# Weights carried in the rows of the samples, four slots of half the size, and one TensorE loop in place of a written-out program

## The chip, the cores and the metric

The kernel runs on one core of a Trainium2 chip. The metric is the device time of one execution in microseconds (us); lower is better. TensorE is called PE in the profile, its weight loads PEld, VectorE DVE, ScalarE ACT, GpSimd POOL, and SP is the engine that issues the transfers (DMAs) here. A transfer between HBM and the core's SBUF is carried by 16 DMA engines, each with a share of the rows.

## What is computed

A factorization machine with a small network on top scores 512 samples of 12500 features (float32 throughout):

```python
x_reg = input_data @ W_lin.T + b_lin                    # input_data is 512 x 12500
emb = input_data @ factors                              # factors is 12500 x 16
sum_squared = jnp.square(emb.sum(axis=1))
squared_sum = (jnp.square(input_data) @ jnp.square(factors)).sum(axis=1)
h = jax.nn.relu(emb @ W1.T + b1)                        # 16 -> 128
h = jax.nn.relu(h @ W2.T + b2)                          # 128 -> 64
dnn_out = h @ W3.T + b3
x = x_reg + 0.5 * (sum_squared - squared_sum)[:, None] + dnn_out
return (0.5 + jax.nn.sigmoid(x) * 5.0).squeeze()
```

The samples are 25.6 MB and are read once. Everything else is small.

## The kernel before

The input is transposed on the host, so that features lie on the 128 partitions and the 512 samples in the columns. The 12500 features make 98 chunks of 128 (the last has 84). For each chunk PE makes two products. The first, here the emb product, has 17 weight columns (16 factors and the linear weight) and adds to the PSUM bank `emb`. The second, the square product, multiplies the squared samples by one weight column `g`, which is -0.5 times the sum of the squared factors of each feature, and adds to the bank `sqs`. Four chunks at a time use the four 32-row quarters of a bank. Each float32 product is two MATMULs and two weight loads.

SP issues all transfers on one queue, in this order: `w`, the weights of all chunks (833 KB); `xs`, the chunk of 84 rows; ten groups `x` of eight chunks (2048 KB each) into a ring of four slots (`RING`); `par`, the small parameters, after the first group; then seven tail pieces `xt` of 4, 4, 2, 2, 2, 2 and 1 chunks, which have room of their own and wait for nothing. From the fifth group on SP waits for `groups_used`, which PE raises when the square products of a group are done.

When `w` has landed, DVE computes `fsq` and `g` of all chunks at once. For each group ACT squares the left half of the columns and DVE the right half; PE does the emb products as soon as the group has landed, and the square products when both halves are squared. The tail goes the same way in smaller pieces. The square products of its last three pieces go straight to the bank `fin` (the final sum of the scores), and `sqs` is copied out by DVE in the middle of the tail. After the last emb product ACT copies `emb` to SBUF in four quarters (128 samples each); PE makes `h1`, `sums` and `h2` from them; ACT and DVE share the ReLUs; PE adds all terms into `fin`; ACT takes the sigmoid, DVE scales it to `y`, SP stores it.

PE's program is written out: every product of every chunk is an instruction of its own.

Of the kernel before, what the change touches and what calls it, by code (L numbers as in the profile page):

```python
# [11 lines left out]
P = 128  # L25
B = 512
# [4 lines left out]
TILES = P // QUAD  # L31
HALF = B // 2
BLOCK = B // TILES
# [4 lines left out]
SHORT = CHUNKS - 1  # L38
GROUP = 2 * TILES
RING = 4  # L40
SLOTS = 2
GROUPS = 10
HEAD = GROUPS * GROUP
TAIL = (4, 4, 2, 2, 2, 2, 1)
DIRECT = len(TAIL) - 3
TAIL_CHUNKS = sum(TAIL)
assert HEAD + TAIL_CHUNKS == SHORT
# [5 lines left out]
C_B1 = C_W3 + 2  # L53
C_B2 = C_B1 + 1
C_BIAS = C_B2 + 1
C_LIN = C_BIAS + 1
# [4 lines left out]


def build(nc, weights, x_groups, x_tail, x_short, params, out):
    with ExitStack() as ctx:
# [9 lines left out]
        x = sb("x", [P, RING, GROUP * B])  # L74
        sq = sb("sq", [P, SLOTS, GROUP * B])
        xt = sb("xt", [P, TAIL_CHUNKS * B])
        sqt = sb("sqt", [P, TAIL_CHUNKS * B])
        xs = sb("xs", [P, B])
        sqs_of_short = sb("sqs_of_short", [P, B])
        w = sb("w", [P, CHUNKS, W])  # L80
        fsq = sb("fsq", [P, CHUNKS, E])
        g = sb("g", [P, CHUNKS])
        par = sb("par", [P, C_ALL])
        zeros = sb("zeros", [P, B], BF16)
# [5 lines left out]
        ones = sb("ones", [P, BLOCK])  # L90
# [10 lines left out]
        w_loaded = sem("w_loaded")  # L101
        loaded = [sem(f"loaded{r}") for r in range(RING)]
        tail_loaded = [sem(f"tail_loaded{t}") for t in range(len(TAIL))]
        par_loaded = sem("par_loaded")
        short_loaded = sem("short_loaded")
        zeros_set = sem("zeros_set")
        short_squared = sem("short_squared")
        groups_used = sem("groups_used")
        act_squared = sem("act_squared")
        dve_squared = sem("dve_squared")  # L110
        fsq_done = sem("fsq_done")
        g_done = sem("g_done")
        emb_done = sem("emb_done")
        sqs_done = sem("sqs_done")
        emb_copied = sem("emb_copied")
        sqs_copied = sem("sqs_copied")
        h1_done = sem("h1_done")
# [3 lines left out]
        ones_set = sem("ones_set")  # L121
# [6 lines left out]

        tail = [(t, sum(TAIL[:t]), n) for t, n in enumerate(TAIL)]

        def h1_of(q):

            return h1[q][:, 0:BLOCK], h1_sb[:, q * BLOCK:(q + 1) * BLOCK]
# [7 lines left out]
        b1 = par[:, C_B1:C_B1 + 1]  # L143
# [6 lines left out]
        @block.sync  # L150
        def _(sp):
            sp.dma_start(w[:, :, :], weights).then_inc(w_loaded, 16)  # L152
            sp.dma_start(xs[0:LAST_ROWS, :], x_short).then_inc(short_loaded, 16)  # L153
            for k in range(GROUPS):
                if k >= RING:
                    sp.wait_ge(groups_used, k - RING + 1)
                sp.dma_start(x[:, k % RING, :], x_groups[k]).then_inc(loaded[k % RING], 16)  # L157
                if k == 0:
                    sp.dma_start(par[:, :], params).then_inc(par_loaded, 16)  # L159
            for t, c, n in tail:  # L160
                sp.dma_start(xt[:, c * B:(c + n) * B], x_tail[:, c * B:(c + n) * B]).then_inc(tail_loaded[t], 16)
            sp.wait_ge(y_done, 1)
            sp.dma_start(out.rearrange("(q b) -> q b", b=BLOCK), y[::QUAD, :]).then_inc(stored, 16)
            sp.wait_ge(stored, 16)

        @block.gpsimd
        def _(pool):

            nc.gpsimd.memset(zeros[:, :], 0.0).then_inc(zeros_set, 1)  # L169
            nc.gpsimd.memset(ones[:, :], 1.0).then_inc(ones_set, 1)  # L170

        @block.scalar
        def _(act):

            nc.scalar.activation(warm[:, :], nc.const_aps.tensor(0.0, (P, 1), F32), ACT.Sigmoid)  # L175


            act.wait_ge(short_loaded, 16)
            nc.scalar.activation(sqs_of_short[0:LAST_ROWS, :], xs[0:LAST_ROWS, :], ACT.Square).then_inc(short_squared, 1)  # L179
            for k in range(GROUPS):  # L180
                act.wait_ge(loaded[k % RING], 16 * (k // RING + 1))
                if k >= SLOTS:
                    act.wait_ge(groups_used, k - SLOTS + 1)
                nc.scalar.activation(sq[:, k % SLOTS, 0:GROUP * B // 2], x[:, k % RING, 0:GROUP * B // 2],  # L184
                                     ACT.Square).then_inc(act_squared, 1)
            for t, c, n in tail:
                act.wait_ge(tail_loaded[t], 16)
                half = slice(c * B, c * B + n * HALF)
                nc.scalar.activation(sqt[:, half], xt[:, half], ACT.Square).then_inc(act_squared, 1)  # L189

            act.wait_ge(emb_done, 1)
            for q in range(TILES):
                cols = slice(q * BLOCK, (q + 1) * BLOCK)
                nc.scalar.copy(emb_sb[:, cols], emb[:, cols]).then_inc(emb_copied, 1)
            act.wait_ge(par_loaded, 16)

            for q in range(1, TILES, 2):
                act.wait_ge(h1_done, q + 1)
                src, dst = h1_of(q)
                nc.scalar.activation(dst, src, ACT.Relu, bias=b1).then_inc(h1_relu[q], 1)  # L200
            act.wait_ge(sums_done, 1)
            nc.scalar.activation(s2[:, :], sums[:, 0:BLOCK], ACT.Square).then_inc(s2_done, 1)
            for q in range(1, TILES, 2):
# [7 lines left out]
        def _(dve):  # L211
            def square(dst, src, done):
                nc.vector.tensor_tensor(dst, src, src, ALU.mult).then_inc(done, 1)  # L213

            dve.wait_ge(w_loaded, 16)
            nc.vector.scalar_tensor_tensor(out=fsq[:, :, :], in0=w[:, :, 0:E], scalar=-0.5, in1=w[:, :, 0:E],  # L216
                                           op0=ALU.mult, op1=ALU.mult).then_inc(fsq_done, 1)
            dve.wait_ge(fsq_done, 1)
            nc.vector.tensor_reduce(g[:, :], fsq[:, :, :], AX_X, ALU.add).then_inc(g_done, 1)  # L219

            for k in range(GROUPS):
                dve.wait_ge(loaded[k % RING], 16 * (k // RING + 1))
                if k >= SLOTS:
                    dve.wait_ge(groups_used, k - SLOTS + 1)
                square(sq[:, k % SLOTS, GROUP * B // 2:], x[:, k % RING, GROUP * B // 2:], dve_squared)
            for t, c, n in tail:
                dve.wait_ge(tail_loaded[t], 16)
                half = slice(c * B + n * HALF, (c + n) * B)
                square(sqt[:, half], xt[:, half], dve_squared)
                if t == DIRECT:  # L230
                    dve.wait_ge(sqs_done, 1)
                    nc.vector.tensor_copy(sqs_sb[:, :], sqs[:, :]).then_inc(sqs_copied, 1)
            dve.wait_ge(par_loaded, 16)

            def relu(tiles, b, done):
                src, dst = tiles
                nc.vector.tensor_scalar(dst, src, b, 0.0, ALU.add, ALU.max).then_inc(done, 1)  # L237


            for q in range(0, TILES, 2):  # L240
                dve.wait_ge(h1_done, q + 1)
                relu(h1_of(q), b1, h1_relu[q])
            for q in range(0, TILES, 2):
                dve.wait_ge(h2_done, q + 1)
                relu(h2_of(q), b2(q), h2_relu)
# [4 lines left out]
        def _(pe):  # L250
# [3 lines left out]
            pe.wait_ge(zeros_set, 1)  # L254

            for acc in (emb, sqs):
                for q in range(TILES):
                    nc.tensor.matmul(acc[QUAD * q:QUAD * (q + 1), :], zeros[:, 0:QUAD], zeros[:, :],  # L258
                                     start=True, stop=True)
# [3 lines left out]
            def products(acc, lhs, width, data, n):  # L263

                pieces = max(1, TILES // n)
                step = B // pieces
                for c in range(n):
                    for k in range(pieces):
                        q = QUAD * ((c * pieces + k) % TILES)
                        last = add(acc[q:q + width, k * step:(k + 1) * step], lhs(c),  # L270
                                   data[:, c * B + k * step:c * B + (k + 1) * step])
                return last

            def factors(first):
                return lambda c: w[:, first + c, :]

            def sums_of_squares(first):
                return lambda c: g[:, first + c:first + c + 1]

            pe.wait_ge(w_loaded, 16)  # L280
            pe.wait_ge(short_loaded, 16)
            add(emb[0:W, :], w[0:LAST_ROWS, SHORT, :], xs[0:LAST_ROWS, :])
            pe.wait_ge(g_done, 1)
            pe.wait_ge(short_squared, 1)
# [112 lines left out]
```

## Time and profile before

| | |
|---|---|
| time, median of 3 runs | 76.85 us (76.62 to 76.99) |
| the profiled execution | 76.86 us |
| its span, from the first to the last instruction | 75.1 us |
| bytes read from HBM | 26.56 MB |
| PE busy | 56.0 us, 75% of the span (526 MATMULs) |
| DVE busy | 34.2 us, 46% |
| ACT busy | 29.0 us, 39% |
| chain that ended last | DMA 61%, PE 22%, DVE 10%, SP's queue 3% |

A row of the timeline gives the start and the length of a run of like instructions, the engine, the line of the kernel, the operation, what it writes and reads, how many there are, and in brackets how long the engine was idle before and what released it. The time of one execution is the span plus a part that lies outside it, here 1.8 us.

### The profile page before, as it was taken

How to read it: one execution, taken by the hardware profiler on the slowest of the kernel's cores; microseconds unless marked ns; L12 is line 12 of the kernel's file. 1: busy time of each engine (PE TensorE's matmuls, PEld its weight loads, DVE VectorE, ACT ScalarE, POOL GpSimd, SP SyncE). 2: the span in 40 equal slices, each digit the busy share in tenths (PEclk: the TensorE clock that was granted, in tenths of full speed). 3: DMA queues.
4: the chain of work that ended last, by engine and by line, in shares of the span. 5: the costliest groups of instructions: out<-in, count | busy, mean ns of one | idle time of the engine just before them, and what ended most of it. 6: DMA issues, size and time to landing. Idle time of an engine off the chain costs nothing.

```text
span 75.1 us, 1196 instructions
## 1 busy us (share of the span) xinstructions
PE 56.0 (75%) x526; PEld 13.8 (18%) x526; DVE 34.2 (46%) x25; ACT 29.0 (39%) x30; POOL 0.9 (1%) x6
## 2 busy tenths in 40 slices
PE   3404599968967797359998679776986799999950
PEld 0000002201111011012121111111111132356720
DVE  0009909229066092056092380741915948565340
ACT  6103009028064090054090360721905737556640
POOL 4000000000000000000000000000000000000000
PEclk9999999999999999995699999999999999999998
DMA  2798999999999999999999999999999999810000
GB/s 32 273 423 359 428 449 436 419 419 419 419 419 428 445 445 419 463 419 419 419 419 436 419 419 410 419 428 428 428 423 419 402 408 408 311 47 0 9 0 1
DMA packets 2846, 26.63 MB, mean 355 GB/s; under 512 B 322, under 2 KB 454, under 8 KB 1306
## 3 DMA queue, kind: packets, MB, share of 16 engines
q1 hardware_dynamic: 2842, 26.56, 85.2%
q8 instruction: 4, 0.07, 0.4%
HBM read 26.56 MB, written 0.00 MB: 354 GB/s over the span
## 4 chain that ended last, share of the span: by engine, by line
DMA 61%; PE 22%; DVE 10%; SPq 3%; issue 1%; ACT 0%
DMA x<-x_groups 61%; PE sqs L252 11%; DVE sq L213 9%; PE emb L252 5%; PE fin L252 3%; PE h L342 1%; SPq L159 1%; SPq L153 1%; SPq L152 1%; PE emb L347 0%; SPq L157 0%; PE sums L252 0%; ACT sig L208 0%; DVE y L247 0%; PE h L347 0%
## 5 line engine op out<-in xcount | busy, mean ns | idle before, releaser
L213 DVE TENSOR_TENSOR sq<-x 128x2048 f32<-128x2048 f32 x10 | 22.9, 2293 | 27.2 <-DMA x<-x_groups 27.2
L184 ACT ACTIVATE sq<-x 128x2048 f32<-128x2048 f32 x10 | 19.2, 1917 | 32.8 <-DMA x<-x_groups 32.8
L252 PE MATMUL emb<-x,w 128*17 128x512 f32 x160 | 20.9, 643 | 6.4 <-DMA x<-x_groups 6.4
L252 PE MATMUL sqs<-sq,g 128*1 128x512 f32 x160 | 19.7, 611 | 3.8 <-DVE sq L213 3.8
L252 PEld LDWEIGHTS emb<-x,w 128*17 128x17 f32 x160 | 3.9, 100 | 23.4 <-DMA x<-x_groups 16.2
L252 PEld LDWEIGHTS sqs<-sq,g 128*1 128x1 f32 x160 | 3.7, 84 | 20.1 <-ACT sq L184 12.8
L213 DVE TENSOR_TENSOR sqt<-xt 128x512 f32<-128x512 f32 (+2 forms) x7 | 5.5, 804 | 2.7 <-DMA xt<-x_tail 2.6
L189 ACT ACTIVATE sqt<-xt 128x512 f32<-128x512 f32 (+2 forms) x7 | 5.1, 724 | 4.1 <-DMA xt<-x_tail 4.1
L252 PE MATMUL emb<-xs,w 84*17 84x512 f32 x2 | 1.9, 1036 | 4.0 <-DMA xs<-x_short 4.0
L252 PE MATMUL emb<-xt,w 128*17 128x256 f32 (+2 forms) x56 | 4.8, 425 | 0.0
L216 DVE SCALAR_TENSOR_TENSOR fsq<-w 128x1568 f32<-128x1568 f32 x1 | 1.8, 1793 | 5.8 <-DMA w<-weights 5.8
L252 PE MATMUL sqs<-sqt,g 128*1 128x512 f32 (+1 forms) x32 | 3.3, 486 | 0.0
L252 PE MATMUL sqs<-sqs_of_short,g 84*1 84x512 f32 x2 | 1.9, 1035 | 0.9 <-DVE g L219 0.9
L179 ACT ACTIVATE sqs_of_short<-xs 84x512 f32<-84x512 f32 x1 | 0.6, 632 | 4.3 <-DMA xs<-x_short 4.3
L252 PEld LDWEIGHTS emb<-xt,w 128*17 128x17 f32 x56 | 1.6, 98 | 1.9 <-issue 1.3
L219 DVE TENSOR_REDUCE g<-fsq 128x98 f32<-128x1568 f32 x1 | 1.8, 1786 | 0.0
L237 DVE TENSOR_SCALAR h_sb<-h,par 128x128 f32<-128x128 f32 (+1 forms) x3 | 1.0, 345 | 1.4 <-PE h L342 1.4
L258 PE MATMUL emb<-zeros 128*32 128x512 bf16 x4 | 0.6, 608 | 1.3 <-POOL zeros L169 1.3
L175 ACT ACT_TABLE_LOAD x1 | 1.3, 1283 | 0.7 <-PEq L391 0.7
L252 PE MATMUL fin<-sqt,g 128*1 128x128 f32 x40 | 1.5, 272 | 0.0
L342 PE MATMUL h<-emb_sb,par 128*128 128x128 f32 x8 | 1.2, 288 | 0.0
L252 PEld LDWEIGHTS sqs<-sqt,g 128*1 128x1 f32 x32 | 0.8, 84 | 1.7 <-issue 1.3
(43 smaller groups left out, 13.8 us busy)
## 6 DMA issues: line engine op xcount, KB each, us to landing
x<-x_groups SPq DMA_DIRECT2D x10, 2048.0 KB, 16.7
xt<-x_tail SPq DMA_DIRECT2D x2, 1024.0 KB, 18.3
xt<-x_tail SPq DMA_DIRECT2D x4, 512.0 KB, 21.3
w<-weights SPq DMA_DIRECT2D x1, 833.0 KB, 5.0
xt<-x_tail SPq DMA_DIRECT2D x1, 256.0 KB, 22.6
xs<-x_short SPq DMA_DIRECT2D x1, 168.0 KB
par<-params SPq DMA_DIRECT2D x1, 102.0 KB, 9.5
out<-y SPq DMA_DIRECT2D x1, 2.0 KB
```

The source lines that it names most:

```text
L152: sp.dma_start(w[:, :, :], weights).then_inc(w_loaded, 16)
L153: sp.dma_start(xs[0:LAST_ROWS, :], x_short).then_inc(short_loaded, 16)
L159: sp.dma_start(par[:, :], params).then_inc(par_loaded, 16)
L175: nc.scalar.activation(warm[:, :], nc.const_aps.tensor(0.0, (P, 1), F32), ACT.Sigmoid)
L184: nc.scalar.activation(sq[:, k % SLOTS, 0:GROUP * B // 2], x[:, k % RING, 0:GROUP * B // 2], ACT.Square).then_inc(act_squared, 1)
L189: nc.scalar.activation(sqt[:, half], xt[:, half], ACT.Square).then_inc(act_squared, 1)
L213: nc.vector.tensor_tensor(dst, src, src, ALU.mult).then_inc(done, 1)
L216: nc.vector.scalar_tensor_tensor(out=fsq[:, :, :], in0=w[:, :, 0:E], scalar=-0.5, in1=w[:, :, 0:E], op0=ALU.mult, op1=ALU.mult).then_inc(f ...
L219: nc.vector.tensor_reduce(g[:, :], fsq[:, :, :], AX_X, ALU.add).then_inc(g_done, 1)
L237: nc.vector.tensor_scalar(dst, src, b, 0.0, ALU.add, ALU.max).then_inc(done, 1)
L252: return nc.tensor.matmul(acc, weights, data, start=False, stop=True, skip_group_check=True)
L342: nc.tensor.matmul(h1_of(q)[0], par[:, C_W1:C_W1 + H1], emb_sb[:, q * BLOCK:(q + 1) * BLOCK], start=True, stop=True).then_inc(h1_done, 1)
```

## The change

The weights no longer come in a transfer of their own. On the host each group's row gets the weights of its chunks behind the samples: a row of a group is now four chunks of samples (8192 bytes) and 4 x 17 weights (272 bytes), 8464 bytes in all, 1058 KB per group. There are 24 groups of four chunks, through a ring of four slots, so a slot is half as large as before. The last two chunks (128 and 84 rows of 2116 bytes) have a transfer each. `par` is issued behind the fourth group.

DVE squares the factors of each group right before its half of the samples (`fsq`, 128x64), and the square products use these 16 columns as weights in place of the single column `g`; the sum over the 16 rows is taken at the end, by 16 ones in `par`. Only the last two chunks still reduce to `g`. SP reuses a slot when the emb products and both halves of the squares of its group are done; the square products no longer gate it, and the squares have four slots of their own in place of two.

PE's program is a loop of six laps over the four slots (`Fori`, with waits on a register), and behind it the two end chunks. In the order of PE's program the square products of the last group come ahead of the emb products of the two end chunks. The biases are written into spare rows of `emb` by the first matmul, so ReLUs of the first layer need no bias and the product with `ones` falls away. `sqs` is copied out after the loop, so its product with `par` stands in the final part.

```diff
+GROUP = TILES
+XW = GROUP * B
+ROW = XW + GROUP * W
 RING = 4
-SLOTS = 2
-GROUPS = 10
-TAIL = (4, 4, 2, 2, 2, 2, 1)
+LAPS = 6
+GROUPS = LAPS * RING
+ENDS = (P, LAST_ROWS)
+SQUARES = ((0, XW // 2), (XW // 2, XW))
...
-            sp.dma_start(w[:, :, :], weights).then_inc(w_loaded, 16)
-            sp.dma_start(xs[0:LAST_ROWS, :], x_short).then_inc(short_loaded, 16)
-            for k in range(GROUPS):
-                if k >= RING:
-                    sp.wait_ge(groups_used, k - RING + 1)
-                sp.dma_start(x[:, k % RING, :], x_groups[k]).then_inc(loaded[k % RING], 16)
-                if k == 0:
+            for n in range(GROUPS):
+                if n >= RING:
+                    sp.wait_ge(embedded, n - RING + 1)
+                    sp.wait_ge(act_squared, n - RING + 1)
+                    sp.wait_ge(dve_squared, n - RING + 1)
+                sp.dma_start(xw[:, n % RING, :], groups[n]).then_inc(loaded[n % RING], 16)
+                if n == RING - 1:
                     sp.dma_start(par[:, :], params).then_inc(par_loaded, 16)
-            for t, c, n in tail:
-                sp.dma_start(xt[:, c * B:(c + n) * B], x_tail[:, c * B:(c + n) * B]).then_inc(tail_loaded[t], 16)
+            for t, end in enumerate((end0, end1)):
+                sp.dma_start(xe[0:ENDS[t], t, :], end).then_inc(end_loaded[t], 16)
...
+            a, b = SQUARES[1]
+            for n in range(GROUPS):
+                r = n % RING
+                dve.wait_ge(loaded[r], 16 * (n // RING + 1))
+                if n >= RING:
+                    dve.wait_ge(squares_used, n - RING + 1)
+                slot = fsq[:, r, :].rearrange("p (c k) -> p c k", k=E)
+                factor_squares(slot, factors(r)).then_inc(fsq_done, 1)
+                square(sq[:, r, a:b], xw[:, r, a:b])
...
+            dve.wait_ge(squares_used, GROUPS)
+            nc.vector.tensor_copy(sqs_sb[:, :], sqs[:, :]).then_inc(sqs_copied, 1)
...
+            with pe.Fori(0, LAPS) as lap:
+                for r in range(RING):
+                    n = lap * RING + r
+                    pe.wait_ge(loaded[r], (lap + 1) * 16)
+                    emb_products(r).then_inc(embedded, 1)
+                    pe.wait_ge(act_squared, n + 1)
+                    pe.wait_ge(dve_squared, n + 1)
+                    square_products(r).then_inc(squares_used, 1)
...
+            for t, rows in enumerate(ENDS):
+                pe.wait_ge(end_loaded[t], 16)
+                by_quarters(emb, W, xe[:, t, B:B + W], xe[:, t, 0:B], rows).then_inc(embedded, 1)
...
+            end_squares(0, ENDS[0])
...
+            end_squares(1, ENDS[1])
             for q in range(TILES):
                 pe.wait_ge(h1_relu[q], 1)
...
+            pe.wait_ge(sqs_copied, 1)
+            row_product(fin, lambda q: column(C_SQ), quarters(sqs_sb))
             pe.wait_ge(s2_done, 1)
```

On SP's queue all transfers before the change stand so (from the first to the last, `x` a group, `xt` a tail piece):

```order
L152 DMA w<-weights 128x1666
L153 DMA xs<-x_short 84x512
L157 DMA x<-x_groups 128x4096
L159 DMA par<-params 128x204
L157 DMA x<-x_groups 128x4096 x3
L157 DMA x<-x_groups 128x4096 [waits groups_used] x6
L161 DMA xt<-x_tail 128x2048 x2
L161 DMA xt<-x_tail 128x1024 x4
L161 DMA xt<-x_tail 128x512
```

and after it so (`xw` a group with its weights, `xe` an end chunk):

```order
L135 DMA xw<-groups 128x2116 x4
L137 DMA par<-params 128x202
L135 DMA xw<-groups 128x2116 [waits dve_squared,act_squared,embedded] x20
L139 DMA xe<-end 128x529
L139 DMA xe<-end 84x529
```

The first transfer is now a whole group, and the waits of the ring cover 20 issues in place of 6. On PE, the part around the last transferred data stood so before, from the last two tail pieces to the second ReLU layer's products:

```order
L252 MATMUL fin<-sqs_sb,par 1x128 [waits sqs_copied]
L252 MATMUL fin<-sqs_sb,par 1x128 x3
L252 MATMUL emb<-xt,w 17x256 [waits tail_loaded5]
L252 MATMUL emb<-xt,w 17x256 x3
L252 MATMUL emb<-xt,w 17x128 [waits tail_loaded6]
L252 MATMUL emb<-xt,w 17x128 x3
L252 MATMUL fin<-sqt,g 1x128 [waits dve_squared,act_squared]
L252 MATMUL fin<-sqt,g 1x128 x7
L252 MATMUL fin<-sqt,g 1x128 [waits dve_squared,act_squared]
L252 MATMUL fin<-sqt,g 1x128 x3
L342 MATMUL h_0<-emb_sb,par 128x128 [waits emb_copied]
```

and after the change the same place, from the last slot of the loop's lap on, reads:

```order
L224 MATMUL emb<-xw 17x512 [waits loaded3]
L224 MATMUL emb<-xw 17x512 x3
L249 REGISTER_ALU
L224 MATMUL sqs<-sq,fsq 16x512 [waits dve_squared,act_squared]
L224 MATMUL sqs<-sq,fsq 16x512 x3
L244 REGISTER_ALU
L244 COMPARE_AND_BRANCH
L224 MATMUL emb<-xe 17x128 [waits end_loaded0]
L224 MATMUL emb<-xe 17x128 x3
L224 MATMUL emb<-xe 17x128 [waits end_loaded1]
L224 MATMUL emb<-xe 17x128 x3
```

A wait for DVE's and ACT's squares now stands ahead of the last emb products; before, the last emb products stood ahead of the last squares' products. Behind the quarters of `h1`, PE's order was this before:

```order
L252 MATMUL sums<-emb_sb,par 1x128 x4
L347 MATMUL emb<-h_sb,par 64x128 [waits h1_relu0]
L347 MATMUL emb<-h_sb,par 64x128 [waits h1_relu1]
L347 MATMUL h_0<-h_sb,par 64x128 [waits h1_relu2]
L347 MATMUL h_0<-h_sb,par 64x128 [waits h1_relu3]
L252 MATMUL fin<-emb_sb,par 1x128 x4
L252 MATMUL fin<-s,par 1x128 [waits s2_done]
L252 MATMUL fin<-s,par 1x128 x3
L252 MATMUL fin<-h_sb,par 1x128 [waits h2_relu]
L252 MATMUL fin<-h_sb,par 1x128 x3
```

and is now:

```order
L224 MATMUL sums<-emb_sb,par 1x128 x4
L224 MATMUL fin<-sqe,g 1x128 [waits g_done,dve_squared,act_squared]
L224 MATMUL fin<-sqe,g 1x128 x3
L291 MATMUL emb<-h_sb,par 64x128 [waits h1_relu0]
L291 MATMUL emb<-h_sb,par 64x128 [waits h1_relu1]
L291 MATMUL h_0<-h_sb,par 64x128 [waits h1_relu2]
L291 MATMUL h_0<-h_sb,par 64x128 [waits h1_relu3]
L224 MATMUL fin<-emb_sb,par 1x128 x4
L224 MATMUL fin<-sqs_sb,par 1x128 [waits sqs_copied]
L224 MATMUL fin<-sqs_sb,par 1x128 x3
L224 MATMUL fin<-s,par 1x128 [waits s2_done]
```

Two row products (four MATMULs in the order's count, eight in the trace's) moved in here: the square product of the second end chunk ahead of `h2`, and the one of `sqs_sb` behind `h2`. ACT now takes the ReLUs of quarters 2 and 3 of both layers, DVE those of quarters 0 and 1.

## Rows read from the trace of the kernel before

**Rows 1.** The page: the span in 40 slices; granted clock and DMA share in tenths.
```profile
PEclk9999999999999999995699999999999999999998
DMA  2798999999999999999999999999999999810000
```

**Rows 2.** DVE's timeline: fsq of all weights, groups 0, 1, 3, 4, 5 and 9, tail.
```profile
5.79 1.79 DVE L216 SCALAR_TENSOR_TENSOR fsq<-w 128x1568 f32<-128x1568 f32 x1 [5.79 <-DMA w<-weights]
...
11.33 2.29 DVE L213 TENSOR_TENSOR sq<-x 128x2048 f32<-128x2048 f32 x1 [1.93 <-DMA x<-x_groups]
16.50 2.29 DVE L213 TENSOR_TENSOR sq<-x 128x2048 f32<-128x2048 f32 x1 [2.87 <-DMA x<-x_groups]
...
26.28 2.29 DVE L213 TENSOR_TENSOR sq<-x 128x2048 f32<-128x2048 f32 x1 [2.61 <-DMA x<-x_groups]
32.74 2.29 DVE L213 TENSOR_TENSOR sq<-x 128x2048 f32<-128x2048 f32 x1 [4.16 <-DMA x<-x_groups]
37.64 2.29 DVE L213 TENSOR_TENSOR sq<-x 128x2048 f32<-128x2048 f32 x1 [2.61 <-DMA x<-x_groups]
...
57.25 2.29 DVE L213 TENSOR_TENSOR sq<-x 128x2048 f32<-128x2048 f32 x1 [2.62 <-DMA x<-x_groups]
59.73 1.23 DVE L213 TENSOR_TENSOR sqt<-xt 128x1024 f32<-128x1024 f32 x1 [0.19 <-DMA xt<-x_tail]
62.21 1.98 DVE L213 TENSOR_TENSOR sqt<-xt 128x1024 f32<-128x1024 f32 x2 [1.26 <-DMA xt<-x_tail]
...
67.64 1.02 DVE L213 TENSOR_TENSOR sqt<-xt 128x512 f32<-128x512 f32 x2
```

**Rows 3.** DMA queues from 26 to 33 us: packets, MB, share of 16 engines.
```profile
q8 instruction: 1, 0.02, 1.0%
```

**Rows 4.** The page, its third part: the same queues over the whole span.
```profile
q8 instruction: 4, 0.07, 0.4%
```

**Rows 5.** PE's timeline, from the last group's squares to the end.
```profile
59.69 1.90 PE L252 MATMUL sqs<-sq,g 128*1 128x512 f32 x16 [0.51 <-DVE sq L213]
...
61.62 1.04 PE L252 MATMUL emb<-xt,w 128*17 128x512 f32 x8
62.48 1.04 PE L252 MATMUL sqs<-sqt,g 128*1 128x512 f32 x8
...
67.99 0.83 PE L252 MATMUL emb<-xt,w 128*17 128x256 f32 x16
68.64 0.84 PE L252 MATMUL fin<-sqt,g 128*1 128x128 f32 x24
...
70.82 0.44 PE L347 MATMUL emb<-h_sb,par 128*64 128x128 f32 x4
71.09 0.39 PE L347 MATMUL h<-h_sb,par 128*64 128x128 f32 x4
71.41 0.40 PE L252 MATMUL fin<-emb_sb,par 128*1 128x128 f32 x8
71.63 0.40 PE L252 MATMUL fin<-s,par 128*1 128x128 f32 x8
72.01 0.40 PE L252 MATMUL fin<-h_sb,par 128*1 128x128 f32 x8
```

**Rows 6.** ACT's timeline: the copies of emb, then the last ReLU.
```profile
68.89 0.77 ACT L194 COPY emb_sb<-emb 128x128 f32<-128x128 f32 x4 [0.60 <-PE emb L252]
...
71.60 0.35 ACT L206 ACTIVATE h_sb<-h,par 64x128 f32<-64x128 f32 x1
```

**Rows 7.** DVE's groups by form: elements and mean ns of one instruction.
```profile
L213 DVE TENSOR_TENSOR sqt<-xt 128x1024 f32<-128x1024 f32 x2 | 2.5, 1226 | 1.4 <-DMA xt<-x_tail 1.4
...
L216 DVE SCALAR_TENSOR_TENSOR fsq<-w 128x1568 f32<-128x1568 f32 x1 | 1.8, 1793 | 5.8 <-DMA w<-weights 5.8
...
L213 DVE TENSOR_TENSOR sqt<-xt 128x256 f32<-128x256 f32 x1 | 0.4, 418 | 0.0
```

**Rows 8.** Windows: busy time (x count) of PE, PEld, DVE, ACT, POOL; PEclk, DMA.
```profile
37.00:57.00 20.00, 16.12 (x140) 3.04 (x132) 9.17 (x4) 7.66 (x4) 0.00 (x0) 1.00 1.00 421
```

More of the change, by code:

```diff
@@ L60, with build @@
 C_ALL = C_HALF + TILES
-def build(nc, weights, x_groups, x_tail, x_short, params, out):
+ONE_LIN, ONE = 30, 31
+def build(nc, groups, end0, end1, params, out):
     with ExitStack() as ctx:
@@ L127, in build, with factors, quarter @@
         stored = sem("stored")
-        tail = [(t, sum(TAIL[:t]), n) for t, n in enumerate(TAIL)]
-        def h1_of(q):
-            return h1[q][:, 0:BLOCK], h1_sb[:, q * BLOCK:(q + 1) * BLOCK]
+        def factors(r):
+            return xw[:, r, XW:ROW].rearrange("p (c k) -> p c k", k=W)[:, :, 0:E]
+        def quarter(q):
+            return slice(q * BLOCK, (q + 1) * BLOCK)
         def h2_of(q):
@@ L175, in _ @@
             nc.scalar.activation(warm[:, :], nc.const_aps.tensor(0.0, (P, 1), F32), ACT.Sigmoid)
[L178 to L191, printed above, removed]
+            a, b = SQUARES[0]
+            for n in range(GROUPS):
+                r = n % RING
+                act.wait_ge(loaded[r], 16 * (n // RING + 1))
+                if n >= RING:
+                    act.wait_ge(squares_used, n - RING + 1)
+                nc.scalar.activation(sq[:, r, a:b], xw[:, r, a:b], ACT.Square).then_inc(act_squared, 1)
@@ L192, in _ @@
+            for t, rows in enumerate(ENDS):
+                act.wait_ge(end_loaded[t], 16)
+                nc.scalar.activation(sqe[0:rows, t, 0:HALF], xe[0:rows, t, 0:HALF], ACT.Square).then_inc(act_squared, 1)
+            act.wait_ge(embedded, GROUPS + 2)
             for q in range(TILES):
[L193 to L197, printed above, removed]
+                nc.scalar.copy(emb_sb[:, quarter(q)], emb[:, quarter(q)]).then_inc(emb_copied[q], 1)
@@ L204, in _ @@
+            for q in (2, 3):
                 act.wait_ge(h2_done, q + 1)
@@ L211, in _ @@
         def _(dve):
[L212 to L232, printed above, removed]
@@ L233, in _, with factor_squares @@
-            dve.wait_ge(par_loaded, 16)
[L235 to L243, printed above, removed]
+            def factor_squares(dst, f):
+                return nc.vector.scalar_tensor_tensor(out=dst, in0=f, scalar=-0.5, in1=f, op0=ALU.mult, op1=ALU.mult)
@@ new lines, in _ @@
+            for t, rows in enumerate(ENDS):
+                dve.wait_ge(end_loaded[t], 16)
+                factor_squares(fsqe[0:rows, t, :], xe[0:rows, t, B:B + E]).then_inc(fsq_done, 1)
+                square(sqe[0:rows, t, HALF:B], xe[0:rows, t, HALF:B])
+                dve.wait_ge(fsq_done, GROUPS + t + 1)
+                nc.vector.tensor_reduce(g[0:rows, t:t + 1], fsqe[0:rows, t, :],
+                                        AX_X, ALU.add).then_inc(g_done, 1)
+            dve.wait_ge(squares_used, GROUPS)
@@ L274, in factors @@
[L274 to L284, printed above, removed]
-            add(sqs[0:1, :], g[0:LAST_ROWS, SHORT:SHORT + 1], sqs_of_short[0:LAST_ROWS, :])
@@ L286, in _, with emb_products @@
-            for k in range(GROUPS):
-                pe.wait_ge(loaded[k % RING], 16 * (k // RING + 1))
-                products(emb, factors(k * GROUP), W, x[:, k % RING, :], GROUP)
-                pe.wait_ge(act_squared, k + 1)
-                pe.wait_ge(dve_squared, k + 1)
-                products(sqs, sums_of_squares(k * GROUP), 1, sq[:, k % SLOTS, :], GROUP).then_inc(groups_used, 1)
-            def row_product(acc, column, data):
+            def emb_products(r):
+                for c in range(GROUP):
+                    last = add(emb[QUAD * c:QUAD * c + W, :], xw[:, r, XW + c * W:XW + (c + 1) * W],
+                               xw[:, r, c * B:(c + 1) * B])
+                return last
@@ new lines, in square_products @@
+            def square_products(r):
+                for c in range(GROUP):
+                    last = add(sqs[QUAD * c:QUAD * c + E, :], fsq[:, r, c * E:(c + 1) * E],
+                               sq[:, r, c * B:(c + 1) * B])
+                return last
+            with pe.Fori(0, LAPS) as lap:
[6 more added lines that the diff above has]
+                    square_products(r).then_inc(squares_used, 1)
@@ L295, in row_product, with column, by_quarters @@
+            def column(c):
+                return par[:, c:c + 1]
+            def by_quarters(acc, width, weights, data, rows=P):
                 for q in range(TILES):
-                    last = add(acc[QUAD * q:QUAD * q + 1, 0:BLOCK], column(q), data(q))
+                    last = add(acc[QUAD * q:QUAD * q + width, quarter(q)], weights[0:rows, :], data[0:rows, quarter(q)])
                 return last
-            def par_column(c):
-                return par[:, c:c + 1]
-            def block_of(t):
-                return lambda q: t[:, q * BLOCK:(q + 1) * BLOCK]
@@ L305, in tail_products, with row_product, quarters @@
-            def tail_products(t):
-                _, c, n = tail[t]
-                pe.wait_ge(tail_loaded[t], 16)
-                return products(emb, factors(HEAD + c), W, xt[:, c * B:(c + n) * B], n)
-            def tail_square_products(t):
-                _, c, n = tail[t]
+            def row_product(acc, weights, data):
+                for q in range(TILES):
+                    last = add(acc[QUAD * q:QUAD * q + 1, 0:BLOCK], weights(q), data(q))
+                return last
+            def quarters(t):
+                return lambda q: t[:, quarter(q)]
@@ L312, in tail_square_products, with end_squares @@
+            for t, rows in enumerate(ENDS):
+                pe.wait_ge(end_loaded[t], 16)
+                by_quarters(emb, W, xe[:, t, B:B + W], xe[:, t, 0:B], rows).then_inc(embedded, 1)
+            def end_squares(t, rows):
                 pe.wait_ge(act_squared, GROUPS + t + 1)
                 pe.wait_ge(dve_squared, GROUPS + t + 1)
[L314 to L319 removed]
```

156 lines of the change are left out of this document (63 added, 93 removed).

## The prediction

> **What bounds the kernel now.** The page's slices come first [rows 1]: from about 7 to 63 us the DMA engines stand at 9 tenths in every slice, while PE, the busiest other engine, has 75% of the span. The bytes set the pace up to the tail. DVE's timeline then gives the price of the bytes, since DVE starts on a group the moment it has landed [rows 2]: group 5 lands 4.90 us after group 4, two tail pieces of 1024 KB land 2.48 us apart. So one KB costs (4.90 - 2.48) / 1024 = 0.00236 us, and a transfer a fixed 0.06 us besides. One interval is longer: group 4 lands at 32.74, 6.46 us after group 3, 1.56 us late, and all later landings keep that lateness. Exactly in that stretch the queue that loads instructions has a packet on the DMA engines [rows 3], one of four in the span [rows 4]; a landing waits for the slowest of 16 engines, so one engine held up is enough. That this packet is the cause is my inference from the coincidence.
>
> The last group lands at 57.25, and from there PE decides: its square products start at 59.69, its rows then follow each other without a gap, and the last emb products end at 68.82 [rows 5]; ACT copies at 68.89 [rows 6]. From that copy on a chain of small steps leads to the final product at 72.01 and to the end of the span 3.09 us later.
>
> **The change, part by part.** Bytes: the same samples, weights and parameters are read, so the change can win nothing there. I follow four stretches.
>
> *The landing of the last group.* Before, the first transfer (833 KB) landed at 5.79 [rows 2]. The first is now 1058 KB: 5.79 + 225 x 0.00236 = 6.32. Between 5.79 and 11.33 two transfers (2216 KB) landed, which by the prices above take 5.35; the rest, 0.19 us, I put down to the start and keep. A group costs 2.48 + 34 x 0.00236 = 2.56, so 23 more are 58.88. The parameters cost 0.27 (16.50 - 11.33 - 4.90). Sum: 6.32 + 0.19 + 58.88 + 0.27 = 65.66. Bounds: with no fixed cost per transfer, as if rows of 8464 bytes were as cheap as those of 16384, a group is 1058 / 2048 x 4.90 = 2.53, and the landing 64.97; a rival below is dearer.
>
> This sum holds no late instruction packet. PE's 1052 MATMULs and weight loads drew four packets [rows 4], about one per 263. The new program has about 312 written out, of which 128 are the loop's body: the body lies within the first 263, and at most one packet falls due, behind the loop, when nothing is left to load. So the 1.56 us are saved. By the Trainium skill (Runtime: NRT & Kernel Launch, Instruction fetch mechanics) instructions come in blocks of 256, and a taken branch forces a fetch only if its target lies outside the two blocks at hand. The spacing of the packets agrees, and by that rule the jump back, over some 140 instructions, would draw none.
>
> The smaller ring: a slot is free when DVE has squared its half, about 1.4 us after landing, with three groups (7.7 us) still queued. In front of the DMA engines stands 7.7 us of work; a new issue needs not nearly that. If this cover were gone, each microsecond of delay per group would cost 24. The Trainium skill (DMA: Bandwidth & Descriptors, Anatomy of one DMA) gives each transfer about 2.0 us fixed beside its bytes, and (Rules for kernel authors) wants at least 1 MiB per transfer. Eight more transfers (28 for 20) would by that add 16 us if nothing overlapped; the trace has 0.06 each, so 0.5 in all, which my price per group contains.
>
> *From that landing to the last emb product.* DVE has two instructions where it had one. Its rows by form [rows 7] give (1226 - 418) / 768 = 1.05 ns per element and 0.15 us fixed; the 64 columns of factors cost 0.22, the half of the samples (1024 columns) 1.23. Two in a row overlap by 0.09 (0.69 + 0.42 in 1.02) [rows 2], so 1.36 us, to 67.03. PE's emb products of the group (0.86 to the next, 61.62 to 62.48 [rows 5]) hide below that. The squares reach PE 0.15 later (57.25 + 2.29 = 59.54, then 59.69). The square products take 0.86, the first end chunk 0.22 (as from 71.41 to 71.63), the second 0.40 to its end, the copy follows 0.07 later: 67.03 + 0.15 + 0.86 + 0.22 + 0.40 + 0.07 = 68.73. The end chunks themselves land long before PE comes to them: 265 and 174 KB are about 1.2 us, so near 66.8, while PE wants them at 68.04. So the landing of the last whole group sets the end, and through the square products that stand ahead of the end chunks. Before, the copy was at 68.89 [rows 6]: 0.16 gained, out of 1.56. The rest is the smaller tail that went with the change: 1.4 us of squares and 0.86 us of products that the old order kept off the last emb product by cutting the tail into ever smaller pieces.
>
> *From the copy to the last product.* Before, 72.01 - 68.89 = 3.12. `h2` began 1.93 after the copy; the second end chunk's row product now stands ahead of it, 0.22: 2.15. The second half of `h2` starts 0.27 later (70.82 to 71.09), 2.42. Its ReLUs, quarters 2 and 3, are now both ACT's, one behind the other; before, each engine had one of them. The last ReLU started 0.51 behind that half (71.09 to 71.60), 2.93 if nothing delays it, 3.2 if a whole ReLU of 0.35 goes ahead; I take 3.06, ending at 3.41, and PE follows 0.06 later, 3.47. PE alone would be there at 3.40: the product of `emb_sb` at 71.41 - 68.89 + 0.22 = 2.74, and three of 0.22. So +0.35 (0.28 to 0.49). DVE's copy of `sqs` (0.69 us before) runs while ACT copies `emb`, since DVE is done with the end chunks by then; if not, it would delay the first ReLU by some tenths.
>
> *Rest.* The start matmuls (4 for 10, with five memsets in front) are over before the first group lands at 6.3 us. The biases cost nothing, the spare rows being there. Square products with 16 weight columns for 1 take the columns of the data either way, as the emb products with 17 do. The loop's register work runs ahead while PE waits for a landing.
>
> Sum: 68.73 + 3.47 + 3.09 = 75.29, against 75.1 of the profiled execution, +0.19. With the 1.76 us outside the span (76.86 - 75.1) that is **77.05 us**; the profiled execution is within 0.01 of the median, 76.85.
>
> **The rivals.**
>
> *Slower: the loop fetches instructions.* If each of the five jumps back drew a packet, an engine would be held up each time. What one does where it hits the engine that is last is in the trace: 1.56 us [rows 2, 3]. The other packets of before left no step in the landings, so not every hit counts; with one that does the time is 78.6, with more it climbs further. It decides from the first hit on a late engine. Against it speaks the size of the body.
>
> *Slower: odd rows are dearer.* Rows of 8464 bytes start at odd places. The old groups' rows are all round; the first transfer had rows of 6664 bytes, but its landing is mixed with the start and doesn't tell. Halving the row from 16384 to 8192 bytes cost 0.03 us per 1024 KB (2.48 against 4.90 / 2); if odd rows cost that once more, it is 0.7 over 23 groups, and the time 77.75. It decides from 0.01 a group on. In the Trainium skill (DMA: Bandwidth & Descriptors, How a descriptor splits into AXI transactions) a row that doesn't start on 256 bytes costs the beats ahead of it too, here on average 4 on 265; by that estimate it would be 0.9 us and 77.9. No row of this trace settles it.
>
> *Faster: no fixed cost per transfer.* If the 0.06 us belong to the tail pieces alone, the last landing is 64.97, and the start's 0.19 may fall away with the separate small transfers: 77.05 - 0.69 - 0.19 = 76.2. Against it: the tail pieces were queued behind each other just as the groups will be.
>
> *Slower: PE's clock.* From 33 to 37 us the clock stood at about half, 1.2 of 2.4 GHz, behind PE's wait for the late group 4 [rows 1, 2]. From 37 to 57 it stayed at 1.00 with PE busy for 16.12 of 20 us [rows 8]; the new groups have about the same share (two times 1.04 of 2.56), in shorter pieces. Had it fallen at the end, the square products and the end chunks would take 1.3 us more and the small products about 1 more: near 79.
>
> **How the numbers follow.** The forecast has 0.56; with its bounds (0.3 for the start and the prices, 0.2 for DVE and the ReLUs) it reaches from 76.5 to 77.6. The loop's packets have 0.11, dear rows 0.10, the clock 0.04, the faster case 0.19. What one can tell from no change here is 0.5%, 0.38 us, so below 76.47 is faster and above 77.23 slower. Faster: 0.19 and 0.05 of the forecast's low end and of cheaper starts, 0.24. Slower: 0.25 and 0.13 of the forecast's high end, 0.38. Same: 0.38. The range from 76.1 to 78.5 leaves out the loop's packets, the clock and the faster case's far end.
>
> **What the profile would show.** Right: landings 2.56 us apart without a step; group 23 landing near 65.7; at most one instruction packet before that; PE's last square group at about 67.2, ahead of the end chunks; the copy of `emb` near 68.7; the final product 3.5 us behind it. Wrong: several instruction packets and a step in the landings; intervals above 2.6 or below 2.54; a first landing far from 6.3; gaps on PE at the lap's end; end chunks that PE waits for.

## The result, and the profile after

| | before | after |
|---|---|---|
| median | 76.73 us (76.35 to 76.99, 4 runs) | 77.89 us (77.47 to 78.06, 4 runs) |
| ratio, 95% interval | | 1.0146 (1.0086 to 1.0207) |
| profiled execution, span | 76.86 us, 75.1 us | 78.06 us, 76.2 us |

The change makes the kernel 1.5% slower, beyond what the measurement leaves open. The forecast was 77.05 us; the measured time lies 0.84 us above it and within the stated range (76.1 to 78.5).

DVE's timeline of the changed kernel shows the landings, as [rows 2] did before; DVE starts on a group with its `fsq`. Shown are groups 0, 3, 4 and the last four:

```profile
5.85 0.23 DVE L186 SCALAR_TENSOR_TENSOR fsq<-xw 128x64 f32<-128x64 f32 x1 [5.85 <-DMA xw<-groups]
...
13.56 0.22 DVE L186 SCALAR_TENSOR_TENSOR fsq<-xw 128x64 f32<-128x64 f32 x1 [1.26 <-DMA xw<-groups]
...
16.36 0.22 DVE L186 SCALAR_TENSOR_TENSOR fsq<-xw 128x64 f32<-128x64 f32 x1 [1.43 <-DMA xw<-groups]
...
57.46 0.23 DVE L186 SCALAR_TENSOR_TENSOR fsq<-xw 128x64 f32<-128x64 f32 x1 [1.20 <-DMA xw<-groups]
...
60.02 0.23 DVE L186 SCALAR_TENSOR_TENSOR fsq<-xw 128x64 f32<-128x64 f32 x1 [1.20 <-DMA xw<-groups]
...
63.26 0.23 DVE L186 SCALAR_TENSOR_TENSOR fsq<-xw 128x64 f32<-128x64 f32 x1 [1.87 <-DMA xw<-groups]
...
66.47 0.23 DVE L186 SCALAR_TENSOR_TENSOR fsq<-xw 128x64 f32<-128x64 f32 x1 [1.86 <-DMA xw<-groups]
```

Read the first column as distances. From group 6 to group 21 they are 2.55 to 2.57 throughout (not all are shown; those before, with the parameters among them, are 2.53 to 2.80); then come 3.24 and 3.21, together 1.33 us more than two of 2.56. The step of 6.46 at group 4 of [rows 2] is gone; these two stand in its place. The DMA queues from 61 to 62 us (packets, MB, share of 16 engines) have a row for a packet of instructions; from 0 to 61 us and from 62 to 69 us there is none:

```profile
q14 instruction: 1, 0.01, 2.0%
```

Before, the packets were of 0.02 MB and on q8 [rows 3]; this one is smaller and on another queue. From 69 to 76 us one of the old kind comes:

```profile
q8 instruction: 1, 0.02, 0.9%
```

The trace also keeps the 16 increments by which a transfer raises its semaphore as it lands (the kernel's waits count 16 for each). They say how much of a transfer is late: of group 22's, 15 had come by 62.55 and the last at 63.23; of group 23's, 15 by 65.18 and the last at 66.45. One share of 16 is late by 0.68 and then by 1.27 us; the other 15 are on time, so neither SP's issue nor the ring is what is late.

PE's timeline from the last landing on answers to [rows 5]:

```profile
66.50 1.05 PE L224 MATMUL emb<-xw 128*17 128x512 f32 x8 [0.68 <-DMA xw<-groups]
67.98 1.05 PE L224 MATMUL sqs<-sq,fsq 128*16 128x512 f32 x8 [0.43 <-ACT sqe L165]
68.84 0.63 PE L224 MATMUL emb<-xe 128*17 128x128 f32 x16
69.28 0.42 PE L224 MATMUL fin<-sqe,g 128*1 128x128 f32 x8
69.94 1.13 PE L285 MATMUL h<-emb_sb,par 128*128 128x128 f32 x8 [0.25 <-ACT emb_sb L169]
...
73.10 0.40 PE L224 MATMUL fin<-h_sb,par 128*1 128x128 f32 x8
```

and ACT's to [rows 6]:

```profile
69.53 0.77 ACT L169 COPY emb_sb<-emb 128x128 f32<-128x128 f32 x4 [1.39 <-PE emb L224]
...
72.30 0.75 ACT L179 ACTIVATE h_sb<-h,par 64x128 f32<-64x128 f32 x2 [0.56 <-PE h L291]
```

The emb products of the end chunks (68.84) wait behind the last square products (67.98), and these for DVE's squares, not for a transfer. The profile puts the wait at 67.98 down to ACT's `sqe`, for which these products don't wait; of what they wait for, DVE's half of group 23 ended last, at 67.84 (66.62 + 1.22). The granted clock is 1.00 on average over the execution (0.97 before).

### The profile page after: what moved, and what is told of

Same layout as the page of the kernel before. It is cut to its first block, busy times and chain, and to the rows that moved or that the text cites. A ratio compares the mean times of both kernels' runs of the same rounds, so it can differ in the third digit from the quotient of the medians.

```text
span 76.2 us, 1243 instructions
## 1 busy us (share of the span) xinstructions
PE 57.1 (75%) x476; PEld 11.0 (14%) x476; DVE 35.8 (47%) x60; ACT 30.1 (39%) x38; POOL 1.8 (2%) x9
## 4 chain that ended last, share of the span: by engine, by line
DMA 75%; DVE 9%; PE 6%; ACT 3%; issue 2%; SPq 2%
DMA xw<-groups 75%; DVE sq L189 8%; SPq L135 2%; PE h L285 1%; ACT sq L162 1%; PE sqs L224 1%; ACT h_sb L179 1%; PE fin L224 1%; PE emb L224 1%; PE emb L291 0%; PE sums L224 0%; ACT sqe L165 0%; ACT sig L181 0%; ACT emb_sb L169 0%; PE h L291 0%
## 5 line engine op out<-in xcount | busy, mean ns | idle before, releaser
L162 ACT ACTIVATE sq<-xw 128x1024 f32<-128x1024 f32 x24 | 25.4, 1059 | 39.9 <-DMA xw<-groups 39.9
L224 PE MATMUL sqs<-sq,fsq 128*16 128x512 f32 x192 | 26.1, 615 | 9.1 <-DVE sq L189 8.7
L224 PE MATMUL emb<-xw 128*17 128x512 f32 x192 | 26.5, 625 | 4.4 <-DMA xw<-groups 4.0
L189 DVE TENSOR_TENSOR sq<-xw 128x1024 f32<-128x1024 f32 x24 | 29.2, 1218 | 0.0
L186 DVE SCALAR_TENSOR_TENSOR fsq<-xw 128x64 f32<-128x64 f32 x24 | 5.4, 225 | 35.2 <-DMA xw<-groups 35.2
L224 PEld LDWEIGHTS sqs<-sq,fsq 128*16 128x16 f32 x192 | 4.0, 95 | 31.1 <-ACT sq L162 29.4
L224 PEld LDWEIGHTS emb<-xw 128*17 128x17 f32 x192 | 3.5, 98 | 26.1 <-DMA xw<-groups 25.1
L169 ACT COPY emb_sb<-emb 128x128 f32<-128x128 f32 x4 | 0.8, 280 | 1.4 <-PE emb L224 1.4
L285 PEld LDWEIGHTS h<-emb_sb,par 128*128 128x128 f32 x8 | 1.0, 191 | 0.5 <-issue 0.5
L189 DVE TENSOR_TENSOR sqe<-xe 128x256 f32<-128x256 f32 (+1 forms) x2 | 0.8, 416 | 0.0
```

The source lines that it names most:

```text
L162: nc.scalar.activation(sq[:, r, a:b], xw[:, r, a:b], ACT.Square).then_inc(act_squared, 1)
L169: nc.scalar.copy(emb_sb[:, quarter(q)], emb[:, quarter(q)]).then_inc(emb_copied[q], 1)
L186: return nc.vector.scalar_tensor_tensor(out=dst, in0=f, scalar=-0.5, in1=f, op0=ALU.mult, op1=ALU.mult)
L189: nc.vector.tensor_tensor(dst, src, src, ALU.mult).then_inc(dve_squared, 1)
L224: return nc.tensor.matmul(acc, weights, data, start=False, stop=True, skip_group_check=True)
L285: nc.tensor.matmul(h1[q][:, 0:BLOCK], par[:, C_W1:C_W1 + H1], emb_sb[:, quarter(q)], start=True, stop=True).then_inc(h1_done, 1)
```

## The experiments

Three theories were open on the two late landings: **A**, a block of DVE's instructions, whose program had grown from 25 to 60 profiled instructions; **B**, the short rows of the end chunks behind the last group; **C**, a block of another engine's instructions.

**e1_dve_loop.** DVE's groups 4 to 23 in a loop, as PE's:

```diff
-            for n in range(GROUPS):
...
+            def group(r):
...
+            for r in range(RING):
+                dve.wait_ge(loaded[r], 16)
+                group(r)
+            with dve.Fori(1, LAPS) as lap:
+                for r in range(RING):
+                    dve.wait_ge(loaded[r], (lap + 1) * 16)
+                    dve.wait_ge(squares_used, (lap - 1) * RING + r + 1)
+                    group(r)
```

> DVE's first four groups are written out and the other twenty run in a loop of five laps, as PE's do; the work is the same. Theory A: the step of 0.68 and 0.65 us in the landings of the last two groups comes from a block of instructions that DVE's program, twice as long as before, draws at 61.5 us. Then no instruction packet comes before the data ends, the last landing intervals are 2.56, group 23 lands near 65.2, and the time is about 1.3 us lower than the changed kernel's, 76.6. Theory B: the step comes from the two end chunks, whose short rows share the engines with the last group; it stays for the most part and the time stays at 77.9. Theory C: the block belongs to another engine (ACT, SP or PE at the end of its loop): packet and step stay.

Measured: 76.80 us (12 runs), ratio to before 1.0043 (1.0012 to 1.0073), so 1.09 us under the changed kernel by the medians; by the two ratios, each to runs of the kernel before in its own batch, it is 0.8. DVE's timeline, groups 22 and 23, and ACT's start on group 23:

```profile
62.61 0.23 DVE L186 SCALAR_TENSOR_TENSOR fsq<-xw 128x64 f32<-128x64 f32 x1 [1.20 <-DMA xw<-groups]
...
65.21 0.23 DVE L186 SCALAR_TENSOR_TENSOR fsq<-xw 128x64 f32<-128x64 f32 x1 [1.24 <-PE sqs L229]
```

```profile
65.12 1.06 ACT L162 ACTIVATE sq<-xw 128x1024 f32<-128x1024 f32 x1 [1.53 <-DMA xw<-groups]
```

and the one instruction packet in its whole span, from the page; it comes after 68 us:

```profile
q8 instruction: 1, 0.02, 0.1%
```

By its queue it is of PE's kind, and it lies behind the last landing, as it did in the changed kernel. Group 23 lands at 65.1 (ACT starts at 65.12; DVE first waits for PE), where theory A said 65.2, and both steps are gone. At no group does the last of the 16 increments come more than 0.17 us behind the one before it.

**e2_pad_dve.** Sixteen instructions of DVE ahead of everything:

```diff
...
+            for i in range(16):
+                nc.vector.memset(pad[:, i:i + 1], 0.0)
             a, b = SQUARES[1]
```

> Sixteen small memsets on DVE before the first group, while DVE waits for it; nothing else. Theory A: the packet and the step move some 4 to 5 groups earlier (three to four instructions per group), to about group 17 or 18, and the last two intervals are 2.56. Theory B and C: both stay at groups 22 and 23. The end of the span moves by a few tenths at most.

Measured: 77.86 us, a single run. DVE's timeline, groups 16 to 18, 22 and 23:

```profile
47.06 0.23 DVE L187 SCALAR_TENSOR_TENSOR fsq<-xw 128x64 f32<-128x64 f32 x1 [1.19 <-DMA xw<-groups]
...
50.29 0.23 DVE L187 SCALAR_TENSOR_TENSOR fsq<-xw 128x64 f32<-128x64 f32 x1 [1.87 <-DMA xw<-groups]
...
52.85 0.22 DVE L187 SCALAR_TENSOR_TENSOR fsq<-xw 128x64 f32<-128x64 f32 x1 [1.20 <-DMA xw<-groups]
...
63.10 0.23 DVE L187 SCALAR_TENSOR_TENSOR fsq<-xw 128x64 f32<-128x64 f32 x1 [1.19 <-DMA xw<-groups]
...
66.28 0.23 DVE L187 SCALAR_TENSOR_TENSOR fsq<-xw 128x64 f32<-128x64 f32 x1 [1.82 <-DMA xw<-groups]
```

The one packet on q14 ahead of the last landing now comes between 48 and 49 us, five groups earlier,

```profile
q14 instruction: 1, 0.01, 2.0%
```

and the first step with it: 3.23 at group 17. This is DVE's block. But the second step stayed at group 23, 3.18 behind group 22. On that point theory A failed.

**e3_pad_act.** Twelve instructions of ACT ahead of everything:

```diff
...
+            for i in range(12):
+                nc.scalar.activation(pad[:, i:i + 1], nc.const_aps.tensor(0.0, (P, 1), F32), ACT.Square)
             a, b = SQUARES[0]
```

> Twelve small activations on ACT before the first group. Theory C with ACT: the packet and the step move earlier by about four groups. Theory A and B: they stay at groups 22 and 23.

Measured: 77.84 us, a single run. DVE's timeline, groups 21 to 23:

```profile
59.78 0.23 DVE L189 SCALAR_TENSOR_TENSOR fsq<-xw 128x64 f32<-128x64 f32 x1 [1.20 <-DMA xw<-groups]
...
63.18 0.22 DVE L189 SCALAR_TENSOR_TENSOR fsq<-xw 128x64 f32<-128x64 f32 x1 [2.04 <-DMA xw<-groups]
...
66.35 0.23 DVE L189 SCALAR_TENSOR_TENSOR fsq<-xw 128x64 f32<-128x64 f32 x1 [1.81 <-DMA xw<-groups]
```

The q14 packet between 61 and 62 us and the steps (3.40 and 3.17) stay; a second q14 packet, between 65 and 66 us, is new. So ACT has blocks of its own, but the one at 61.5 us isn't ACT's.

**e5_ends_early.** The end chunks' transfers go ahead of group 4:

```diff
                     sp.dma_start(par[:, :], params).then_inc(par_loaded, 16)
-            for t, end in enumerate((end0, end1)):
-                sp.dma_start(xe[0:ENDS[t], t, :], end).then_inc(end_loaded[t], 16)
+                    for t, end in enumerate((end0, end1)):
+                        sp.dma_start(xe[0:ENDS[t], t, :], end).then_inc(end_loaded[t], 16)
```

> The changed kernel with the transfers of the two end chunks issued behind the parameters, ahead of group 4, so that nothing stands behind group 23 in the queue; they are still worked on last. All groups from the fourth on land 1.2 us later. DVE's block still comes (group 21 to 22), so the first step of about 0.67 stays. The second step, 0.62 to 0.65 at group 23, was there whenever an engine had been held up before and not in the kernel with DVE's loop. If it comes from the end chunks' rows behind the last group, the last interval is 2.56 here; if it belongs to the engine that was held up, it is again about 3.2.

Measured: 78.98 us, a single run (the groups from the fourth on land later, since the end chunks' bytes now lie ahead of them: 1.5 us at group 21, 61.52 against 60.02, where 1.2 was expected). DVE's timeline, groups 21 to 23:

```profile
61.52 0.23 DVE L186 SCALAR_TENSOR_TENSOR fsq<-xw 128x64 f32<-128x64 f32 x1 [1.20 <-DMA xw<-groups]
...
64.86 0.22 DVE L186 SCALAR_TENSOR_TENSOR fsq<-xw 128x64 f32<-128x64 f32 x1 [1.98 <-DMA xw<-groups]
...
67.40 0.23 DVE L186 SCALAR_TENSOR_TENSOR fsq<-xw 128x64 f32<-128x64 f32 x1 [1.18 <-DMA xw<-groups]
```

The first step (3.34) is there, the second isn't (2.54): the last increment is 0.78 us behind the others at group 22 and 0.79 at group 23, where it went from 0.68 to 1.27 in the changed kernel. So the second step needs both: a share that was late before, and the end chunks' rows queued behind the last group. The two together don't always give the 0.65, as e4 shows below; what these rows do to the last group's landing stays open.

**e7_before_pad_pe.** The kernel before, with 40 small matmuls ahead of the first chunk:

```diff
+            for _ in range(40):
+                nc.tensor.matmul(sums[:, 0:BLOCK], zeros[:, 0:P], zeros[:, 0:BLOCK], start=True, stop=True)
```

> The kernel before with 40 small matmuls (80 instructions of PE, zeros into a bank that is set anew) ahead of the first chunk, while PE waits for the weights. If the lateness of 1.56 us at group 4 comes from the packet of PE's instructions, packet and step move ahead by 80 instructions, a bit over one group: the packet to about 22 us, the step to group 3. If it comes from something at that place of the transfers, it stays at group 4.

Measured: 76.78 us, a single run. DVE's timeline, groups 2 to 4; the q8 packet is now between 22 and 24 us:

```profile
21.34 2.29 DVE L213 TENSOR_TENSOR sq<-x 128x2048 f32<-128x2048 f32 x1 [2.61 <-DMA x<-x_groups]
27.77 2.29 DVE L213 TENSOR_TENSOR sq<-x 128x2048 f32<-128x2048 f32 x1 [4.15 <-DMA x<-x_groups]
32.67 2.29 DVE L213 TENSOR_TENSOR sq<-x 128x2048 f32<-128x2048 f32 x1 [2.60 <-DMA x<-x_groups]
```

The interval of 6.43 moved from group 4 [rows 2] to group 3, with the packet. What the prediction took from a coincidence is shown. The increments agree: of group 4 of the kernel before, 15 had come by 31.11 and the last at 32.72; in e7 it is group 3, 26.13 and 27.75.

**e4_unrolled.** PE's loop written out, all else as changed:

```diff
-            with pe.Fori(0, LAPS) as lap:
+            for lap in range(LAPS):
```

> PE's loop is written out (24 groups in a row), all else as in the changed kernel. PE's program again has about a thousand instructions, so three packets fall due before the data ends. If the step of 1.56 us of the kernel before came from such a packet, one or more steps of 0.6 to 1.6 us appear in the landings near these packets, on top of the one at group 22, and the time is 0 to 1.6 us above the changed kernel's, likeliest 78.7. If packets on PE's queue are harmless, it equals the changed kernel's, 77.9.

Measured: 79.19 us (6 runs), ratio 1.0357 (1.0303 to 1.041), 1.3 us above the changed kernel. DVE's timeline, groups 8 and 9, and the queue's row from 26 to 28 us:

```profile
26.62 0.23 DVE L186 SCALAR_TENSOR_TENSOR fsq<-xw 128x64 f32<-128x64 f32 x1 [1.20 <-DMA xw<-groups]
...
30.33 0.22 DVE L186 SCALAR_TENSOR_TENSOR fsq<-xw 128x64 f32<-128x64 f32 x1 [2.35 <-DMA xw<-groups]
```

```profile
q8 instruction: 1, 0.02, 3.5%
```

A block of PE's costs 1.15 us of landing here (3.71 for 2.56). Another, between 43 and 45 us, costs 0.17, and DVE's block between 62 and 64 us costs nothing at group 22. The increments show why: behind the first block one share comes 1.37 us after the middle one of the 16; behind the second that share still does, and another comes 1.54 after it. The landing moves only by what the latest share has grown, so it matters which engine is hit. At group 23, with late shares, the end chunks behind it and a third block of PE's between 65 and 67 us, the step is only 0.22 (63.78 to 66.56), not 0.65.

So the loop does keep PE's blocks away, but in this trace little of the 1.3 us is in the landings: group 23 lands at 66.56, 0.09 behind the changed kernel's. The span is 76.3 against 76.2, and 2.5 us of its 78.76 lie outside the span, against 1.9; its other five runs are longer still, up to 79.70, with 2.7 to 3.0 us outside. Most of the 1.3 us lies there, and its cause stays open.

**e6_lag.** On top of e1, PE's square products run one group behind the emb products, so that the end chunks' emb products come ahead of the last group's square products:

```diff
...
-                    pe.wait_ge(loaded[r], (lap + 1) * 16)
-                    emb_products(r).then_inc(embedded, 1)
                     pe.wait_ge(act_squared, n + 1)
                     pe.wait_ge(dve_squared, n + 1)
-                    square_products(r).then_inc(squares_used, 1)
+                    square_products((r - 1) % RING).then_inc(squares_used, 1)
+                    pe.wait_ge(loaded[r], (lap + 1) * 16)
+                    emb_products(r).then_inc(embedded, 1)
...
```

> DVE's loop as in e1, and PE's square products run one group behind: a lap's part is now the square products of the group before, then the emb products of this one (the first uses a slot of zeros), and the end chunks' emb products come ahead of the last group's square products. The end chunks' own square products go behind the emb_sb product, and DVE copies sqs behind its first two ReLUs. If the order on PE is what costs the 3.06 us from the last landing to the copy of emb, the copy comes at about 1.65 us behind the landing (end chunk 1 lands 1.2 later, 0.4 of products), h1 then waits for the square products, 2.5 behind the landing in place of 3.5, and the time falls by 1.0, to 75.8, under both kernels. Rival: the end chunks' landing or the longer final part takes the gain back, 76.5 or more.

Measured: 75.84 us (75.71 to 76.04, 6 runs), ratio to before 0.9897 (0.9861 to 0.9933): faster than both kernels. Group 23 lands at 65.3 on PE; PE's timeline from there:

```profile
65.34 1.05 PE L239 MATMUL emb<-xw 128*17 128x512 f32 x8
66.23 0.64 PE L239 MATMUL emb<-xe 128*17 128x128 f32 x16
66.92 1.05 PE L239 MATMUL sqs<-sq,fsq 128*16 128x512 f32 x8
67.90 1.16 PE L302 MATMUL h<-emb_sb,par 128*128 128x128 f32 x8
```

ACT's row of the copy:

```profile
66.93 0.77 ACT L174 COPY emb_sb<-emb 128x128 f32<-128x128 f32 x4
```

And in e1, which has the changed kernel's order, PE's products of group 23 and of `h1`:

```profile
65.14 1.05 PE L229 MATMUL emb<-xw 128*17 128x512 f32 x8
...
68.67 1.13 PE L290 MATMUL h<-emb_sb,par 128*128 128x128 f32 x8 [0.25 <-ACT emb_sb L169]
```

The layer `h1` starts 2.6 us behind that landing; in e1 it is 3.5 and in the changed kernel 3.4 (66.50 to 69.94). The copy comes at 66.93, 1.6 behind the landing and no longer what PE waits for.

## Why the forecast was 0.84 us short

**The range held by luck.** The forecast's own bounds ended at 77.6, and 77.89 lies above them. It lies within the range only where dear rows were put (77.75 to 77.9), and rows were not dear; a block of instructions of any engine but PE stood in no rival.

**The price of the bytes was right.** 2.56 us per group was forecast and 2.55 to 2.57 measured. No fixed cost (2.53) and odd rows dearer by 0.03 would together give 2.56 too, but the packets of the two traces rule that out: the median packet of a row of 16384 bytes took 615 ns and of 8192 bytes 312.5, and a line through the two puts 8464 bytes at 323; the changed kernel's took 321. Odd rows are not dearer, and each row costs some 10 ns beside its bytes (2 x 312.5 - 615), so the fixed cost is real (8 of the 128 rows per engine make 0.08 us, where 0.06 was taken); these two rivals fall. The 0.04 us more per group, by which the dear rows came to 77.9, don't show either.

**The start was too dear.** The first landing was put at 6.32, with 0.19 more behind it; it came at 5.85, 0.06 later than the much smaller `w` of [rows 2]. Whatever fills the time up to the first landing, 225 KB more lengthened it by no more than that. The 0.19 behind it were there (groups 1 to 5 and the parameters took 13.21 us, 13.07 by their prices). Group 21 would have landed at 60.54 by the forecast's sum; it landed at 60.02, 0.52 earlier.

**The step that failed: "at most one packet falls due, behind the loop, when nothing is left to load".** It counted PE's program alone. PE's own packet does come behind the loop, at 69 us, and the five jumps back draw none: the rival of the fetching loop falls. The rule of the Trainium skill (Runtime: NRT & Kernel Launch, Instruction fetch mechanics), by which a jump back into the two blocks at hand forces no fetch, agrees with this; that page has blocks of one size, 16 KiB, for all engines, where the trace has 0.02 MB for PE's and 0.01 MB for DVE's, and the trace decides. The change, though, wrote 24 groups of two instructions each into DVE's program, and DVE's block falls due at 61.5 us. It costs 0.68 us at group 22 and, with the end chunks behind it, 0.65 at group 23 (e1, e2, e5). That the block is DVE's and makes the first step is shown; how the end chunks' rows make the second is not. So the 1.56 us that the loop on PE saved (e7) were mostly spent on DVE: -0.52 + 1.33 is the +0.81 by which group 23 landed late (66.47 against 65.66).

**From the landing to the copy: right.** 3.07 forecast, 3.06 measured (66.47 to 69.53). That the square products ahead of the end chunks are what costs there is shown by e6, which turned the order (and moved three small steps with it): `h1` follows the landing 1.0 us sooner than in e1, and the time fell by 0.96 us against it.

**The final part: 0.10 too short.** 3.57 from the copy to the last product (69.53 to 73.10) against 3.47. The two ReLUs on ACT go one behind the other, as was said, and end 3.52 behind the copy (72.30 + 0.75 - 69.53) where 3.41 was taken; 3.57 lies within the bound of 3.61 (which took 3.2 for 2.93 + 0.35; that is 3.28, and the bound 3.69).

**The sum.** +0.81 for the landing, -0.01, +0.10, and 0.1 more outside the span (78.06 - 76.2 against 1.76) make 1.0 of the 1.01 us between the forecast and the profiled execution. The sum without any packet was sound: e1, which has none before the last landing, ran at 76.80, 0.25 under the forecast.

**Slips that change nothing.** Transfers go from 20 to 27, seven more and not eight, and 65.66 + 1.36 is 67.02. The 2.0 us fixed per transfer, which the prediction takes from the Trainium skill (DMA: Bandwidth & Descriptors, Anatomy of one DMA), stand there for GpSimd's path, while SP issues here; the sum doesn't use them.

**The other rivals.** The clock did not fall: the granted clock is 1.00 over the execution, where before a stretch stood at about half [rows 1].

## What to carry to other kernels

Where transfers fill all 16 engines, as here, a block of instructions that PE or DVE loads can make one share of a transfer's 16 late, and the landing waits for that share (0.68 us for DVE's block, 1.56 for PE's). So when a change shortens one engine's program and lengthens another's, count the written-out instructions of both, and look for an instruction row in the window ahead of a landing that is late. Look also at what stands ahead of the last landed data's products in the program's order: here the order on PE was worth 0.96 us, and the lateness 1.09 (0.8 by the ratios).

## What was not expected

- A block of DVE's or ACT's instructions comes on another queue (q14, 0.01 MB) than PE's (q8, 0.02 MB), and where DVE's made a landing late, it was by 0.67 to 0.84 us (0.68 after, 0.67 in e2, 0.84 in e3, 0.78 in e5) against 1.15 (e4) to 1.56 us for PE's. The packet itself is shorter than the lateness: 2.0% of 16 engines' 1 us is 0.32 us for DVE's, and 1.0% of 16 engines' 7 us is 1.1 us for PE's [rows 3]. What fills the rest is open.
- A lateness of 0.67 us stays for 13 us without growing (e2, from 50.29 to 63.10) and then nearly doubles at the last group, where the short rows of the end chunks stand behind it; without them it doesn't (e5).
- A block that leaves no step can still hold up an engine. In the kernel before, the second of the four made another share late from group 8 on (its last two increments at 51.81 and 52.31, the other 14 by 50.69), but it stayed behind the share that was late already.
